# Outer products of 512 batches: stores of half the rows of sixteen batches instead of all rows of eight

**Trace summary.** How to read it: one execution, slowest core, us unless ns; L and a number is a source line. 1 busy time by engine, 2 the same in 40 slices (tenths; PEclk the granted TensorE clock), 3 DMA queues, 4 the chain that set the end, 5 groups by cost and what they waited for, 6 DMA issues and landing times.

```text
span 339.0 us, 2882 instructions
## 1 busy us (share of the span) xinstructions
PE 270.9 (80%) x766; PEld 118.1 (35%) x766; DVE 228.2 (67%) x547; ACT 197.0 (58%) x503; POOL 13.6 (4%) x20
## 2 busy tenths in 40 slices
PE   8999999999999888888987988898888899830000
PEld 6767644334334333323332432333332233300000
DVE  6878888888888667766776776677677668740000
ACT  2668788887667765555676555567755556760000
POOL 6710000000000000000000000000000000000000
PEclk9999999999999999999998999999999999995555
DMA  6999999999999999999999999999999999999993
GB/s 172 385 375 354 279 328 402 427 427 429 419 423 424 433 431 425 422 425 428 429 426 426 423 427 425 427 422 425 429 429 426 422 427 427 428 425 425 433 404 170
DMA packets 14800, 136.35 MB, mean 402 GB/s; under 512 B 1568, under 2 KB 2944, under 8 KB 7040
## 3 DMA queue, kind: packets, MB, share of 16 engines
q1 hardware_dynamic: 14464, 135.91, 97.8%
q10 hardware_dynamic: 320, 0.26, 0.3%
HBM read 1.43 MB, written 134.74 MB: 402 GB/s over the span
## 4 chain that ended last, share of the span: by engine, by line
DMA 57%; PE 24%; ACT 5%; issue 1%; SPq 1%; DVE 1%; ACTq 0%; DVEq 0%
DMA out_dram<-inter 57%; PE banks L422 16%; ACT inter L545 5%; PE banks L356 3%; PE banks L413 3%; PE banks L331 1%; SPq L260 1%; DMA v_sb<-in_L_rec_v_dram 1%; DVE inter L624 0%; PE banks L377 0%; PE banks L436 0%; PE banks L474 0%; PE banks L348 0%; PE banks L481 0%; PE banks L338 0%
## 5 line engine op out<-in xcount | busy, mean ns | idle before, releaser
L422 PE MATMUL banks<-moving,fixed 128*128 128x512 f32 (+1 forms) x512 | 221.4, 580 | 29.1 <-ACT inter L545 29.1
L545 ACT ACTIVATE inter<-banks,scales 128x256 f32<-128x256 f32 x480 | 184.5, 509 | 97.1 <-issue 78.1
L624 DVE SCALAR_TENSOR_TENSOR inter<-banks,scales,gram 128x256 f32<-128x256 f32 x480 | 192.6, 476 | 24.2 <-DMA out_dram<-inter 24.0
L422 PEld LDWEIGHTS banks<-moving,fixed 128*128 128x128 f32 x512 | 93.5, 190 | 154.8 <-ACT inter L545 76.4
L576 DVE TENSOR_TENSOR moving<-banks,vT 128x512 f32<-128x512 f32 (+1 forms) x32 | 21.1, 658 | 43.8 <-DMA out_dram<-inter 33.6
L356 PE MATMUL banks<-x_all,pick 32*128 32x512 f32 (+1 forms) x64 | 34.1, 613 | 0.0
L356 PEld LDWEIGHTS banks<-x_all,pick 32*128 32x128 f32 x64 | 9.4, 182 | 21.9 <-issue 21.0
L413 PE MATMUL banks<-sides 32*128 32x256 f32 x112 | 10.8, 406 | 0.0
L523 ACT ACTIVATE inter<-banks 128x512 f32<-128x512 f32 x14 | 7.6, 594 | 5.0 <-PE banks L413 5.0
L602 DVE COPY inter<-banks 128x512 f32<-128x512 f32 x14 | 9.0, 686 | 2.0 <-PE banks L413 1.9
L413 PEld LDWEIGHTS banks<-sides 32*128 32x128 f32 x112 | 7.8, 191 | 1.3 <-issue 0.7
(11 more groups left out here) (40 smaller groups left out, 23.2 us busy)
## 6 DMA issues: line engine op xcount, KB each, us to landing
out_dram<-inter SPq DMA_DIRECT2D x60, 2048.0 KB, 28.7
out_dram<-inter SPq DMA_DIRECT2D x6, 1024.0 KB, 7.9
out_dram<-inter SPq DMA_DIRECT2D x4, 256.0 KB, 3.2
out_dram<-inter SPq DMA_DIRECT2D x2, 512.0 KB, 3.7
x_rows<-in_r_x_dram SPq DMA_DIRECT2D x1, 512.0 KB, 5.4
x_all<-in_r_x_dram SPq DMA_DIRECT2D x1, 512.0 KB, 6.2
out_dram<-linear SPq DMA_DIRECT2D x1, 512.0 KB, 12.1
w_rows<-in_L_rec_w_dram ACTq DMA_DIRECT2D x1, 128.0 KB, 5.5
```

The costliest lines, as they stand in the source:

```text
L422: pe.matmul(STEPS[(k * MADE_STEPS + a) % len(STEPS)][:, 0:sets, :].rearrange("p s f -> p (s f)"), fixed[:, a, :, :].rearrange("p q c -> p ...
L545: move = act.activation(inter[:, slot_of(k, s), t * F:(t + 1) * F], STEPS[(k * MADE_STEPS + a) % len(STEPS)][:, s, :], ACT.Copy, scale=sca ...
L624: fill = dve.scalar_tensor_tensor(inter[:, slot_of(k, s), t * F:(t + 1) * F], SPREADS[k % 2][:, s, :], scales[:, t, eight(k, s):eight(k, s ...
```

**Starting point.**

- median of three runs: 340.25 us (338.34 to 340.62)
- profiled execution, its own time: 340.77 us
- its span: 339.0 us
- busy: TensorE, VectorE, ScalarE, GpSimd: 80%, 67%, 58%, 4%
- TensorE's granted clock over the span: 0.946
- moved by DMA: 136.35 MB, mean 402 GB/s
- chain that ended last: DMA 57%, TensorE 24%, ScalarE 5%
- stores of 2 MB: 60, first issued at 27.7 us, last at 305.9 us, median 28.7 us from issue to landing

**Reference program.**

```python
linear = w * x
vv = v @ v.T
inter = jnp.einsum('bi,bj,ij->bij', x, x, vv)
return jnp.concatenate([linear, inter.reshape(B, -1)], axis=1)
```

**Modification.** A pass is now one group of 16 consecutive batches, two sets side by side as column tiles of 64 partitions. Partition (b, q) of a slot holds rows 16q to 16q+15 of one half (128 rows) of batch b, so a pass makes two stores of 2 MB, one for each half of the rows, and the first is issued after half the pass. There are 30 passes, all alike. `gram`, `gram_sides` and `fixed` are kept for both halves; those of the second half of `gram` are made inside the first pass. The spread of x for `moving` and the one for VectorE are now separate matmuls. In the head, x of groups 1 and 2 is loaded from memory to the 32 rows of each batch (`x_tiles`), where a matmul had spread it. One more matmul on zeros precedes the head.

```diff
-    PASSES = [((1, 0, g),) for g in range(PER_CHUNK)]
-    PASSES += [((m, r, g), (m + 1, r, g)) for m in range(0, LANES, SETS) for r in range(P // CHUNK)
-               for g in range(PER_CHUNK) if m + r > 0]
+    GROUP = 2 * SET
+    TILES = GROUP // SET
+    GROUPS = B // GROUP
+    PASSES = range(GROUPS - HEAD_BATCHES // GROUP)
-    RUNS = F // RUN
+    RUNS = P // RUN
+    PER_BANK = 2
+    SET_BANKS = MADE_STEPS // PER_BANK
+    PASS_BANKS = H * SET_BANKS
-    MID = 4
+    MID = 3
-    WARMING = (4, 2)
+    WARMING = (4, 3)
...
-            for k, sets in enumerate(PASSES):
-                sp.wait_ge(act_moved, act_steps(k, MADE_STEPS - 1))
-                for s in range(len(sets)):
-                    sp.wait_ge(dve_filled, set_number(k, s) + 1)
-                    b = eight(k, s) * SET
-                    sp.dma_start(inter_out[b:b + SET, :].rearrange("b (q f) -> q b f", q=RUNS),
-                                 inter[:, slot_of(k, s), :]).then_inc(stored[slot_of(k, s)], DMA)
+            for k in PASSES:
+                for h in range(H):
+                    sp.wait_ge(act_moved, act_steps(k, (h + 1) * SET_BANKS - 1))
+                    sp.wait_ge(dve_filled, set_number(k, h) + 1)
+                    b = group(k) * GROUP
+                    sp.dma_start(inter_out[b:b + GROUP, h * P * F:(h + 1) * P * F].rearrange("b (q f) -> b q f", q=RUNS),
+                                 inter[:, slot_of(k, h), :]).then_inc(stored[slot_of(k, h)], DMA)
...
-            def spread_sets(k, to):
-                (m, r, g), sets = PASSES[k][0], len(PASSES[k])
-                rows = slice(r * CHUNK, (r + 1) * CHUNK)
-                pe.matmul(to[:, 0:sets, :].rearrange("p s f -> p (s f)"), pick[rows, g, :, :].rearrange("p k c -> p (k c)"),
-                          x_all[rows, m:m + sets, :].rearrange("p s f -> p (s f)"),
-                          start=True, stop=True).then_inc(spread, 1)
+            def spread_x(k, to, picks):
+                m, n = group(k) * GROUP // P, group(k) * GROUP % P
+                rows = slice(n // CHUNK * CHUNK, (n // CHUNK + 1) * CHUNK)
+                return pe.matmul(to, picks[rows, :], x_all[rows, m, :], start=True, stop=True)
+
+            def spread_sides(k):
+
+                at = group(k) * GROUP % CHUNK // SET
+                for g in range(TILES):
+                    mm = spread_x(k, SIDES_SPREAD[:, g, :], pick[:, at + g, :, :].rearrange("p k c -> p (k c)"))
+                mm.then_inc(sides_spread, 1)
+
+            def spread_rows(k):
+                at = group(k) * GROUP % CHUNK
+                spread_x(k, ROWS_SPREADS[k % 2][:, 0, :],
+                         rows_pick[:, at:at + GROUP, :].rearrange("p b q -> p (b q)")).then_inc(rows_spread, 1)
...
-            def make_step(k, a):
-                sets = len(PASSES[k])
-                pe.matmul(STEPS[(k * MADE_STEPS + a) % len(STEPS)][:, 0:sets, :].rearrange("p s f -> p (s f)"),
-                          fixed[:, a, :, :].rearrange("p q c -> p (q c)"),
-                          moving[k % 2][:, 0:sets, :].rearrange("p s f -> p (s f)"),
-                          start=True, stop=True).then_inc(made, 1)
+            def make_bank(k, a):
+
+                h, first = a // SET_BANKS, a % SET_BANKS * PER_BANK
+                for u in range(PER_BANK):
+                    for g in range(TILES):
+                        mm = pe.matmul(STEPS[(k * PASS_BANKS + a) % len(STEPS)][g * P // TILES:(g + 1) * P // TILES, u, :],
+                                       fixed[:, first + u, h, :, :].rearrange("p c q -> p (c q)"), moving[k % 2][:, g, :],
+                                       start=True, stop=True)
+                mm.then_inc(made, 1)
...
-            pe.wait_ge(head_pick_ready, 1)
-            pe.wait_ge(x_first_loaded, DMA)
-            pe.wait_ge(x_head_zeroed, 2)
-            spread_head(1, FIRST_SPREAD[:, 0, :])
             make_first_pair()
...
-            act.dma_start(x_head[0:CHUNK, :], x[0:CHUNK, :]).then_inc(x_first_loaded, DMA)
+            for i, n in enumerate(LOADED):
+                act.dma_start(x_tiles[i][:, :], x[n * FOUR:(n + 1) * FOUR, :].rearrange("e (a f) -> e a f", a=1)
+                              .to_broadcast([FOUR, PAD, F])).then_inc(x_tiles_loaded[i], DMA)
+            act.dma_start(x_head[0:CHUNK, :], x[0:CHUNK, :]).then_inc(x_head_loaded, DMA)
...
             dve.wait_ge(head_vT_ready, 1)
-            dve.wait_ge(head_spread, 1)
-            dve.tensor_tensor(sides[1][:, :], FIRST_SPREAD[:, 0, :], head_vT[:, :], ALU.mult).then_inc(head_sides_ready, 1)
+            for i, n in enumerate(LOADED):
+                dve.wait_ge(x_tiles_loaded[i], DMA)
+                dve.tensor_tensor(sides[n % 2][:, :], x_tiles[i][:, :], head_vT[:, :], ALU.mult).then_inc(head_sides_ready, 1)
...
-                    for t in range(GRAM_STEPS):
-                        if s * GRAM_STEPS + t == len(sets) * GRAM_STEPS // 2 and k < LAST:
-
-                            dve.wait_ge(spread, k + 2)
-                            make_sides(k + 1, SPREADS[(k + 1) % 2])
-                        fill = dve.scalar_tensor_tensor(inter[:, slot_of(k, s), t * F:(t + 1) * F],
-                                                        SPREADS[k % 2][:, s, :], scales[:, t, eight(k, s):eight(k, s) + 1],
-                                                        gram[:, t, :], ALU.mult, ALU.mult)
+                    for t in range(GRAM_STEPS):
+                        fill = dve.scalar_tensor_tensor(inter[:, slot_of(k, h), t * F:(t + 1) * F],
+                                                        ROWS_SPREADS[k % 2][:, 0, :], scale(k, h, t),
+                                                        gram[:, h, t, :], ALU.mult, ALU.mult)
                     fill.then_inc(dve_filled, 1)
```

More of the change, by code:

```diff
@@ L89, in pairwise_interactions @@
         v_sb = sb("v_sb", [P, H, K])
-        head_pick = sb("head_pick", [P, HEADS - 1, P])
+        x_tiles = [sb(f"x_tiles{n}", [P, F]) for n in LOADED]
+        head_pick = sb("head_pick", [P, HEADS - SPREAD_FROM, P])
         head_v = sb("head_v", [P, H, FOUR, PAD])
@@ L100, in pairwise_interactions @@
         vT = sb("vT", [P, F])
-        gram_sides = sb("gram_sides", [P, GRAM_PAIR, RUNS, SET])
-        gram = sb("gram", [P, GRAM_STEPS, F])
-        fixed = sb("fixed", [P, MADE_STEPS, RUNS, SET])
+        gram_sides = sb("gram_sides", [P, H, GRAM_PAIR, GROUP, RUNS])
+        gram = sb("gram", [P, H, GRAM_STEPS, F])
+        fixed = sb("fixed", [P, MADE_STEPS, H, SET, RUNS])
         scales = sb("scales", [P, RUN, ROWS])
-        moving = [sb(f"moving{n}", [P, SETS, F]) for n in range(2)]
+        moving = [sb(f"moving{n}", [P, TILES, F]) for n in range(2)]
         inter = sb("inter", [P, SLOTS, RUN * F])
@@ L151, in pairwise_interactions, with set_number, slot_of, stores_before @@
         AT = HEAD_STEPS * (HEADS - 2)
-        SPREADS = [bank[AT % RING], bank[(AT + 4) % RING]]
+        SIDES_SPREAD = bank[AT % RING]
         GRAMS = [EXTRA] + [bank[(AT + n) % RING] for n in (-2, -1, 1)]
-        STEPS = [bank[(AT + n) % RING] for n in (2, 3)] + GRAMS
+        STEPS = [bank[(AT + n) % RING] for n in (2, 3)] + GRAMS[0:3]
+        ROWS_SPREADS = [bank[(AT + 4) % RING], GRAMS[3]]
+        LATE_GRAMS = [GRAMS[2], GRAMS[3], STEPS[0], STEPS[1]]
         def act_steps(k, a):
[L158 to L175, removed]
+            return MOVED + k * PASS_BANKS + a + 1
+        def set_number(k, h):
+            return H * k + h
+        def slot_of(k, h):
+            return (HEADS // HEAD_STORES + set_number(k, h)) % SLOTS
+        def stores_before(k, h):
+            n = set_number(k, h)
+            return n // SLOTS + (HEAD_STORES if slot_of(k, h) < HEADS // HEAD_STORES else 0)
+        def group(k):
+            return HEAD_BATCHES // GROUP + k
+        def scale(k, h, t):
+            n = h * GROUPS + group(k)
+            return scales[:, t, n:n + 1]
         idle_zeroed = sem("idle_zeroed")
@@ L182, in pairwise_interactions @@
         x_pair_loaded = [sem(f"x_pair_loaded{n}") for n in range(PAIRS)]
-        x_first_loaded = sem("x_first_loaded")
+        x_tiles_loaded = [sem(f"x_tiles_loaded{n}") for n in LOADED]
+        x_head_loaded = sem("x_head_loaded")
         x_all_loaded = sem("x_all_loaded")
@@ L264, in _ @@
             for i in range(SLOTS):
-                uses = [stores_before(k, s) + 1 for k in range(len(PASSES)) for s in range(len(PASSES[k])) if slot_of(k, s) == i]
+                uses = [stores_before(k, h) + 1 for k in PASSES for h in range(H) if slot_of(k, h) == i]
                 sp.wait_ge(stored[i], DMA * max(uses))
@@ L273, in _ @@
                                base=0, pattern=[[-1, P]], channel_multiplier=1).then_inc(ident_ready, 1)
[L276 to L289, removed]
+            pool.wait_ge(ident_ready, 1)
+            pool.memset(x_head[CHUNK:2 * CHUNK, :], 0.0).then_inc(x_head_zeroed, 1)
```

(131 more changed lines are left out.)

86 lines of the change are left out of this document (50 added, 36 removed).

**Forecast.** The prediction took the stores, at 426 GB/s, to bound the kernel after about 60 us, with TensorE setting the pace of production in the weak stretch before. Sum: 340.25 - 4.3 - 1.4 = 334.5 us, range 328 to 347.

**After the run.** The kernel now needs 3.1% more time.

The changed kernel takes 350.14 us (349.92 to 350.40) beside 339.72 us of the kernel before, each the median of four runs: a ratio of 1.0311, 95% interval 1.0271 to 1.0350, or 10.4 us more. The profiled execution took 350.4 us with a span of 348.3 us.

What follows compares the result with a forecast made beforehand.

Steps and rivals of the forecast that it cites:

- The stores' order: From 33 to 52 us, neighbouring partitions writing to eight batches lose 5.4 us; four fifths, 4.3 us, expected back.
- The two spreads: On the chain to the first stores, the spreads of 0.77 and 0.63 us go, replaced by loads: 1.4 us saved.
- TensorE keeps up: In the passes, column tiles overlap: 7.1 us a pass and some 1.6 us of spreads, under the stores' 9.8 us.
- The rival named as strongest: In the passes, the two column tiles take turns: 14.1 + 1.6 us a pass, 493 us; chance of slower 0.21.

**Why the prediction was wrong.**

The prediction was 334.5 us, 328 to 347; the change took 350.14 us, 10.4 us more than before. The cause is two costs, neither of them in the sum. The new x loads make the head late: 5.6 us when only they are put into the kernel before. And the passes give TensorE three times as many matmul instructions, with which the stores that bound the kernel land more slowly: 5.0 us when only the passes are put in, and 0.6 us, less than the noise, when the same passes make each PSUM bank with one matmul in place of four. That fetching the instructions takes the time of the DMA is the explanation that fits; no run isolates it.

**The stores' order, 4.3 us expected back: wrong.** The prediction saw 249 to 345 GB/s between 33 and 52 us at a full DMA share and blamed the order in which neighbouring partitions write, with 4 MB handed over at a time. With only the destinations of the stores taken over the ratio is 0.998 (0.995 to 1.001) and the rates are 248, 290 and 357 GB/s. With the passes of the change, which hand over 2 MB every half pass, they are 254, 256 and 348 GB/s. What makes the weak stretch stays open. The trace of the kernel before shows that 16 KB packets take up to 1.5 us in it, where most take 0.611 us later, and that the landings of one store, within 2.2 us of each other at 33 us, lie 10 us apart by 62 us; every kernel run here has the stretch.

**The two spreads, 1.4 us expected back: wrong in sign.** Two matmuls that spread x over the partitions stood on the chain with 0.77 and 0.63 us, the second of them only behind the issue of the first store. The loads that replace them were not priced. Each brings four rows to 128 partitions and reports landed from four DMA engines only, at 5.8 and 8.8 us. VectorE waits for both before its copies of the first group, so the first store is issued at 9.68 us and not at 6.99 us. TensorE has pauses (busy for 1.59 and 1.36 us of 2.00 from 7 to 9 and from 9 to 11 us), the first record of a granted clock of 1.00 comes at 17.48 us and not at 5.56 us, its matmuls of the head take nearly twice as long until about 17 us, and the head ends 5.4 us later. With the second product moved behind the copies the changed kernel took 347.83 us, so VectorE's order is part of it; with the same rows brought by eight loads of one row each, on 16 engines, the loads landed in 2.0 us and the kernel before took 340.53 us beside 339.98 us: no cost, and still no gain. The first products then start 0.3 us earlier (5.47 for 5.78 us) but their eight records take 1.17 us instead of 0.65 us; the first record of a granted clock of 1.00 comes at 7.14 us there. The Trainium skill, "DMA: Bandwidth & Descriptors", section "Why a DMA increments its semaphore by 16 and not by 1", says that such a DMA runs on the largest number up to 16 that divides the slowest dimension of both its sides. For four rows to 128 partitions that is four, and the trace agrees with four landings.

**TensorE keeps up: right.** The two column tiles overlap. A pass of 64 records took 7.06 us where 7.1 was forecast, with 1.49 us of spreads for some 1.6. The rival named as strongest, tiles that take turns, did not come; the slower time came by a way that the prediction did not name.

**What the sum left out: the instructions.** The prediction asked of the many more matmuls only whether TensorE would be quick enough, and put their cost to the stores at nothing without a reason. TensorE's matmul records go from 766 to 2,304, each with a weight load, and the packets of its instruction queue from 6 to 18 of 16 KB. TensorE does not wait for them: its passes take 7.06 us with 18 packets as with 7. But the profile counts these packets on the same 16 DMA engines that store the output without pause. The engine that lands last falls back further in the course of the run, and the eight buffers wait for it. With the passes alone and 18 packets the kernel took 346.05 us, 1.0146 of the kernel before; with the same passes, array time and stores, but one matmul a bank and 7 packets, which computes other values, 340.78 us or 1.0017. That is 0.40 us a packet. From 66 us on the mean of a store's 16 landings comes 4.921 us after that of the store before with 6 packets (the kernel before), 4.925 with 7 (one matmul a bank), 4.930 with 9 (the kernel before with each matmul of its passes split in two), 4.934 with 10 (two matmuls a bank) and 4.955 with 18 (four a bank); the last landing comes every 4.93 us with 6 and 5.03 us with 18.

So the cost follows the number of TensorE's matmul instructions. How it arises is less sure. Four matmuls a bank in two column tiles also bring twice as many columns of `moving` to TensorE, but the kernels with 9 and 10 packets bring no more than before and lie on the same line. A packet takes some 0.9 us in the trace; ten more of them, as many as come after 66 us, would on their own delay the mean of 16 landings by 0.6 us, and it is delayed by 1.9 us over 55 stores. With the passes alone the last landing also comes a steady 5.1 us after that of the store before from 150 to 300 us, and does not jump at each packet. So more goes with these instructions than a packet's own time on one engine. The run that was to raise the packets without matmuls, by 28 satisfied waits ahead of each step, took 411.25 us because TensorE itself became slower than the stores. The Trainium skill, "Runtime: NRT & Kernel Launch", section "Instruction fetch mechanics", has instructions come in blocks of 16 KiB, 256 instructions each, and calls the cost of a block mostly hidden. The blocks agree with the trace (two times 2,304 records over 256 are 18), and so does the hidden cost as far as TensorE goes; the time of this kernel, whose bound is the DMA, rose with the blocks.

**What to carry to other kernels.**

Where stores keep all DMA engines busy to the end, count the instructions as well as the bytes: passes with three times the matmul instructions cost 5.0 us here though TensorE never waited for them. Before a load goes on the first path, look at how many engines it runs on (four for these loads of four rows to 128 partitions, 16 for loads of one row to 32) and at who waits for it in order. A full DMA share beside a low rate does not tell what is wrong; moving one suspect alone, as with the stores' destinations, does.

**What the runs showed of the hardware that was not expected.**

A kernel bound by its stores slowed by 0.40 us for each 16 KB packet of TensorE's instructions (18 packets against 7), though TensorE's own passes kept their 7.06 us. Satisfied waits are not free for TensorE either: 28 of them ahead of each step, 14 instructions, left it idle for 0.40 to 0.56 us before most matmuls of 0.88 us that otherwise follow one another at once. The DMA engines do not stay level: the 16 parts of one store land 7 to 13 us apart at the end of the kernels bound by their stores, and in the last 8.3 us of the changed kernel the DMA share is 0.27 and less. The granted-clock column can read 1.00 where the trace has no record of the clock yet, as ahead of 17.48 us in the changed kernel; the length of the matmuls tells more there.
